# Layer 2 of a four-layer transformer kernel as a pipeline over groups: experts between the attentions of the next group, three normalisations beside the expert jobs

### What does this kernel compute?

```python
# _L2_attn_ref: 16 query heads of 8, 4 key/value heads
x = x + global_latent_attn(rmsnorm(x, norm1_w), ...)   # causal, keys and values from a latent of 32
x = x + local_gqa_attn(rmsnorm(x, norm2_w), ...)       # causal, window of 32
# _L2_ffn_ref
shared = silu(xf @ shared_w1.T) * (xf @ shared_w2.T) @ shared_w3.T      # hidden 512
scores = sigmoid(xf @ router_w.T)
_, top_idx = top_k(scores + expert_bias, 2)
h = silu(h1) * h2 * gates[:, :, None]                                   # 8 experts, hidden 128
return shared + einsum('teh,edh->td', h, w3)
# reference
x = _layernorm(x + _L2_attn_ref(x, ...))
x = _layernorm(x + _L2_ffn_ref(x, ...))
```

### What was edited?

The layer's loop is cut into parts. An iteration now runs the global attention of group g, the experts of group g-1, and the local attention of group g and its layer norm, in this order; the first iterations and the last are written out as parts of their own, and the loop covers groups 2 to 6. Inside the expert stage, between its jobs, stand the layer norm behind the experts of the group before that (`behind`), the RMS norm ahead of the local attention (`here`), and the RMS norm ahead of the next group's global attention (`ahead`). The squares of the two RMS norms are made on GpSimd, and the weight multiply that goes with the transposed result is on ScalarE. The tokens, transposed tokens and norm results that now live across stages have tiles in `probT` and `bias_t`.

```diff
@@ -1795,11 +1795,10 @@
...
-        def narrow(tag, wq, wkv, wo, latent, window):
+        def narrow(tag, xnT, wq, wkv, wo, latent, window):
...
-            xnT = bigB[:, 0, :]
...
@@ -2104,19 +2103,71 @@
...
-        def take_twice(group):
+        def flat_l2(ap):
+            return ap.rearrange("p t d -> p (t d)")
+        prob_t = probT[:, :, :, :].rearrange("p a b c -> p (a b) c")
+        bias_flat = bias_t[:, :, :].rearrange("p h s -> p (h s)")
+        xe_tok, xeT, r_l2, xn_g = as_tokens(prob_t[:, 0, :]), prob_t[:, 1, :], as_tokens(prob_t[:, 2, :]), prob_t[:, 3, :]
+        xn_l, y_l, y_g = bias_flat[:, 0:512], as_tokens(bias_flat[:, 512:1024]), as_tokens(bias_flat[:, 1024:1536])
+        def take_first():
             with nc.Block(no_gpsimd_drain=True) as block:
                 @block.vector
                 def _(dve):
-                    dve.tensor_copy(x_tok[:, :, :], x_all[:, bass.ts(group, NT), :])
+                    dve.tensor_copy(x_tok[:, :, :], x_all[:, 0:NT, :])
+        def l2_norm(group, ahead):
+            summed, stat, mean, step_s, x_done, turned, fresh = [bsem(f"l2n_{n}") for n in
+                                                                 ("summed", "stat", "mean", "step", "x", "turned", "fresh")]
+            with nc.Block(no_gpsimd_drain=True) as block:
+                @block.vector
+                def _(dve):
+                    dve.tensor_tensor(r_l2, x_all[:, bass.ts(group, NT), :], x_tok[:, :, :], ALU.add).then_inc(summed, 1)
+                    dve.wait_ge(summed, 1)
+                    for t in range(NT):
+                        dve.bn_stats(stats[:, t, :], r_l2[:, t, :]).then_inc(stat, 1)
+                    for t in range(NT):
+                        dve.wait_ge(stat, t + 1)
+                        dve.bn_aggr(mv[:, t, :], stats[:, t, :]).then_inc(mean, 1)
+                    dve.wait_ge(mean, NT)
+                    step = Chain(dve, step_s)
+                    step(dve.tensor_scalar(var_e[:, 0:NT], mv[:, 0:NT, 1], LN_EPS, None, ALU.add))
+                    rsqrt(dve, step, var_e[:, 0:NT], rstd[:, 0:NT], newton[:, 0:NT])
+                    for t in range(NT):
+                        dve.tensor_scalar(xe_tok[:, t, :], r_l2[:, t, :], mv[:, t, 0:1], rstd[:, t:t + 1],
+                                          ALU.subtract, ALU.mult).then_inc(x_done, 1)
+                @block.tensor
+                def _(pe):
+                    for t in range(NT):
+                        pe.wait_ge(x_done, t + 1)
+                        nc.tensor.transpose(bank[0][:, t * P:(t + 1) * P], xe_tok[:, t, :], ident).then_inc(turned, 1)
                 @block.scalar
                 def _(act):
-                    act.activation(acc[:, :, :], x_all[:, bass.ts(group, NT), :], ACT.Copy)
-        def l2_experts():
+                    act.wait_ge(turned, NT)
+                    act.activation(xeT, bank[0][:, :], ACT.Copy)
+                    if ahead is not None:
+                        act.wait_ge(fresh, 1)
+                @block.gpsimd
+                def _(pool):
+                    if ahead is not None:
+                        pool.wait_ge(summed, 1)
+                        pool.tensor_copy(x_tok[:, :, :], x_all[:, bass.ts(ahead, NT), :]).then_inc(fresh, 1)
+        def l2_experts(behind=None, here=False, ahead=None):
+            p_stat, p_mean, p_step, l_sq, l_step, l_normed, l_turned, l_done, g_sq, g_step, g_normed, g_turned = [
+                bsem(f"l2s_{n}") for n in ("pstat", "pmean", "pstep", "lsq", "lstep", "lnormed", "lturned", "ldone",
+                                           "gsq", "gstep", "gnormed", "gturned")]
+            chains = {}
             made, negexp, step_s, gated = bsem("l2e_made"), bsem("l2e_exp"), bsem("l2e_step"), bsem("l2e_gated")
             up, silu, hid, down = bsem("l2e_up"), bsem("l2e_silu"), bsem("l2e_hid"), bsem("l2e_down")
@@ -2133,7 +2184,7 @@
                 @block.tensor
                 def _(pe):
                     for t in range(NT):
-                        last = nc.tensor.matmul(bank[7][:, t * NE:(t + 1) * NE], xT[:, t * P:(t + 1) * P], W("l2f", "rw"), start=True, stop=True)
+                        last = nc.tensor.matmul(bank[7][:, t * NE:(t + 1) * NE], xeT[:, t * P:(t + 1) * P], W("l2f", "rw"), start=True, stop=True)
                     last.then_inc(made, 1)
                     def downs(k):
@@ -2150,10 +2201,21 @@
                     for j, (a, b_) in enumerate(jobs):
                         if j >= 2:
                             pe.wait_ge(hid, j - 1)
-                        nc.tensor.matmul(bank[2 * (j % 2)][:, :], a, xT[:, :], start=True, stop=True).then_inc(up, 1)
-                        nc.tensor.matmul(bank[2 * (j % 2) + 1][:, :], b_, xT[:, :], start=True, stop=True).then_inc(up, 1)
+                        nc.tensor.matmul(bank[2 * (j % 2)][:, :], a, xeT, start=True, stop=True).then_inc(up, 1)
+                        nc.tensor.matmul(bank[2 * (j % 2) + 1][:, :], b_, xeT, start=True, stop=True).then_inc(up, 1)
                         if j >= 4:
                             downs(j - 4)
+                        if here and j == 6:
+                            pe.wait_ge(l_normed, NT)
+                            for t in range(NT):
+                                last = nc.tensor.transpose(bank[6][:, t * P:(t + 1) * P], y_l[:, t, :], ident)
+                            last.then_inc(l_turned, 1)
+                        if ahead is not None and j == 9:
+                            pe.wait_ge(g_normed, NT)
+                            pe.wait_ge(l_done, 1)
+                            for t in range(NT):
+                                last = nc.tensor.transpose(bank[6][:, t * P:(t + 1) * P], y_g[:, t, :], ident)
+                            last.then_inc(g_turned, 1)
                     downs(NE)
                 @block.scalar
@@ -2161,6 +2223,12 @@
                     act.wait_ge(made, 1)
                     act.activation(tiny[:, 0, :], bank[7][:, 0:NT * NE], ACT.Sigmoid).then_inc(negexp, 1)
                     for j in range(len(jobs)):
+                        if here and j == 8:
+                            act.wait_ge(l_turned, 1)
+                            act.activation(xn_l, bank[6][:, :], ACT.Identity, scale=W("l2a", "n2")).then_inc(l_done, 1)
+                        if ahead is not None and j == 11:
+                            act.wait_ge(g_turned, 1)
+                            act.activation(xn_g, bank[6][:, :], ACT.Identity, scale=W("l2a", "n1"))
                         act.wait_ge(up, 2 * j + 1)
                         if j >= 2:
                             act.wait_ge(hid, j - 1)
@@ -2180,7 +2248,7 @@
                     def gate(k):
                         dve.wait_ge(down, k + 1)
                         if k == 0:
-                            step(dve.tensor_tensor(r_tok[:, :, :], v3(bank[4][:, :], NT), x_tok[:, :, :], ALU.add))
+                            step(dve.tensor_tensor(r_tok[:, :, :], v3(bank[4][:, :], NT), xe_tok, ALU.add))
                             dve.sem_inc(gated, 1)
                             return
                         for t in range(NT):
@@ -2195,13 +2263,58 @@
                     mxs, h1, h2 = top2(dve, step, sc_, NE)
                     step(dve.tensor_tensor(h1, h1, h2, ALU.add))
                     step(dve.tensor_tensor(weights_of, h1, lg, ALU.mult))
+                    def side(j):
+                        if behind is not None and j == 0:
+                            for t in range(NT):
+                                dve.bn_stats(stats[:, t, :], r_tok[:, t, :]).then_inc(p_stat, 1)
+                            for t in range(NT):
+                                dve.wait_ge(p_stat, t + 1)
+                                dve.bn_aggr(mv[:, t, :], stats[:, t, :]).then_inc(p_mean, 1)
+                        if behind is not None and j == 1:
+                            chain = Chain(dve, p_step)
+                            dve.wait_ge(p_mean, NT)
+                            chain(dve.tensor_scalar(var_e[:, 0:NT], mv[:, 0:NT, 1], LN_EPS, None, ALU.add))
+                            rsqrt(dve, chain, var_e[:, 0:NT], rstd[:, 0:NT], newton[:, 0:NT])
+                        if behind is not None and j == 2:
+                            for t in range(NT):
+                                dve.tensor_scalar(x_all[:, bass.ts(behind, NT), :][:, t, :], r_tok[:, t, :], mv[:, t, 0:1], rstd[:, t:t + 1],
+                                                  ALU.subtract, ALU.mult)
+                        if here and j == 3:
+                            chain = chains["l"] = Chain(dve, l_step)
+                            dve.wait_ge(l_sq, 1)
+                            chain(dve.tensor_reduce(var_e[:, 4:8], y_l, op=ALU.add, axis=AX))
+                            chain(dve.tensor_scalar(var_e[:, 4:8], var_e[:, 4:8], 1.0 / P, RMS_EPS, ALU.mult, ALU.add))
+                        if here and j == 4:
```

(67 more changed lines are left out.)

### What did one profiled run look like?

One profiled execution on the slowest core, in us unless ns is written; L12 is line 12 of the kernel. 1 busy time (PEld: TensorE's weight loads), 2 busy tenths in 40 slices (PEclk: granted clock), 3 DMA queues, 4 the chain that ended last, 5 costly groups with the idle time before them and its releaser, 6 DMA issues. The chain is left out here.

```text
span 4365.3 us, 67132 instructions
## 1 busy us (share of the span) xinstructions
PE 3201.5 (73%) x22126; PEld 2039.6 (47%) x22126; DVE 2678.4 (61%) x8367; ACT 1890.4 (43%) x5232; POOL 1028.6 (24%) x1265
## 2 busy tenths in 40 slices
PE   5888888567888888876686766777767667667656
PEld 3554555334555555553443444434445445445444
DVE  4756666136666665664566555656666767767666
ACT  1644554124445444443233332333356555645635
POOL 1433443034334443320000000000022112213203
PEclk9999999779999999997787787878889788888878
DMA  2000000210000000000000000000000000000000
GB/s 93 3 4 3 3 5 3 101 49 4 3 4 4 2 4 4 4 1 37 1 0 0 0 0 0 0 0 0 1 4 1 4 4 1 4 4 1 4 4 4
DMA packets 21407, 39.96 MB, mean 9 GB/s; under 512 B 2172, under 2 KB 16541, under 8 KB 19928
## 3 DMA queue, kind: packets, MB, share of 16 engines
q1 hardware_dynamic: 18792, 31.82, 2.1%
q0 software_dynamic: 2304, 4.37, 0.4%
HBM read 27.86 MB, written 8.68 MB: 8 GB/s over the span
## 5 line engine op out<-in xcount | busy, mean ns | idle before, releaser
L682 POOL TENSOR_TENSOR prob<-prob,rsum 128x512 f32<-128x512 f32 x512 | 521.8, 1040 | 828.4 <-DVE rsum L617 827.3
L530 PE MATMUL banks<-probT,bigC 128*64 128x256 f32 (+1 forms) x3072 | 396.2, 378 | 150.5 <-DVE probT L628 80.4
L492 PE MATMUL banks<-bigB,bigA 64*128 64x256 f32 (+1 forms) x3072 | 416.7, 393 | 78.5 <-ACT prob L718 32.4
L604 DVE TENSOR_REDUCE nmax<-banks 128x4 f32<-128x1024 f32 x256 | 313.3, 1224 | 126.2 <-PE banks L492 125.9
L530 PEld LDWEIGHTS banks<-probT,bigC 128*64 128x64 f32 x3072 | 199.2, 138 | 335.2 <-ACT probT L739 194.3
L492 PEld LDWEIGHTS banks<-bigB,bigA 64*128 64x128 f32 x3072 | 258.2, 196 | 203.7 <-issue 65.6
L718 ACT ACTIVATE prob<-banks,nmax,tiny 128x256 f32<-128x256 f32 x512 | 284.2, 565 | 70.2 <-DVE nmax L611 66.1
L739 ACT ACTIVATE probT<-banks 128x512 f32<-128x512 f32 (+1 forms) x384 | 213.8, 557 | 186.7 <-PE banks L509 186.4
L718 ACT ACTIVATE prob<-banks,nmax 128x256 f32<-128x256 f32 x512 | 237.9, 477 | 123.7 <-DVE nmax L604 123.6
L628 DVE COPY probT<-banks 128x512 f32<-128x512 f32 (+1 forms) x384 | 246.7, 642 | 48.5 <-PE banks L509 42.5
L509 PEld LDWEIGHTS banks<-w_const,prob 64*128 64x128 f32 x5632 | 212.3, 142 | 116.8 <-issue 95.6
(11 more groups left out here) (465 smaller groups left out, 6642.4 us busy)
## 6 DMA issues: line engine op xcount, KB each, us to landing
home_l<-in_l1f SPq DMA_DIRECT2D x1, 2321.5 KB, 12.8
bigA<-in_l0f SPq DMA_DIRECT2D x4, 578.0 KB, 4.0
bigB<-in_l0f SPq DMA_DIRECT2D x4, 578.0 KB, 5.7
home_l<-in_l2f SPq DMA_DIRECT2D x1, 2312.0 KB, 9.9
home_l0a<-in_l3a SPq DMA_DIRECT2D x1, 2120.0 KB, 10.2
home_l0a<-in_l0a SPq DMA_DIRECT2D x1, 2048.0 KB, 10.2
slots<-prob SPq DMA_DIRECT2D x2, 1024.0 KB, 6.9
bigC<-rpe_rows SPq DMA_DIRECT2D x1, 2048.0 KB, 7.7
```

The costliest lines, as they stand in the source:

```text
L492: mm = nc.tensor.matmul(bank[2 * (i % 2) + e][:, qc * S:qc * S + keys[qc]], bigA[half(e), c, b * S + qc * P:b * S + qc * P + P], keys_of(c ...
L530: mm = nc.tensor.matmul(bank[6][half(e), q0:S], bigC[:, b * SC + kc, v_col(2 * c + e):v_col(2 * c + e) + HD], probT[:, i % 2, e, kc * S:kc ...
L604: reduced = dve.tensor_reduce(nmax[:, i, :, :], banks[:, 2 * (i % 2):2 * (i % 2) + 2, :] .rearrange("p e (q t) -> p e q t", q=SC), op=ALU. ...
L682: pool.tensor_tensor(v, v, rsum[:, i, e, :].unsqueeze(2).broadcast_to([P, SC, S]), ALU.mult)\
```

### How fast was the old version?

| | |
|---|---|
| median of 3 runs | 4382.55 us (4374.87 to 4385.07) |
| the profiled execution's own time | 4367.12 us |
| its span | 4365.3 us |
| mean granted TensorE clock | 0.865 |
| PE (TensorE) busy | 3201.5 us, 73% |
| DVE (VectorE) busy | 2678.4 us, 61% |
| ACT (ScalarE) busy | 1890.4 us, 43% |
| POOL (GpSimd) busy | 1028.6 us, 24% |
| first and last Sigmoid table load of layer 2 (one a group) | 2120.2 and 3066.6 us |

### What was expected?

No engine was taken to bound layer 2, but a chain of stages in which three normalisations stand alone while other engines idle. 112 - 21 + 8 - 4 = 95 us saved gave 4288 us, between 4260 and 4324 us.

### What happened to the run time?

Change in run time: -3.4%.

The changed kernel takes 4232.67 us (median of 4 runs, 4227.18 to 4244.41) against 4382.9 us before (4374.87 to 4385.07): a ratio of 0.9664, 95% interval 0.964 to 0.9688. By the ratio that is 147 us less (137 to 158), by the medians 150.2 us. 95 us were forecast, and the time lies under the range. The profiled execution's span is 4228.2 us against 4365.3 us.

What follows compares the result with a forecast made beforehand.

Steps and rivals of the forecast that it cites:

- Norms, copies of tokens and their gaps: Layer 2: hiding seven post-norms (33 us), six first pre-norms with takes (38 us), seven second pre-norms (41 us) saves 112 us.
- The 4.4 us of the loop's turn stay.: Layer 2's loop, between iterations: the turn keeps its 4.4 us, so nothing is saved there.
- Price of the experts' side work: Layer 2's expert stages: vector work and transposes between the jobs add 3.5 us on each of six stages, 21 us.
- Faster first matmuls: Experts and local attention: TensorE no longer idles through a norm before them; 1 us a group, 8 us back.
- Seven unrolled parts: Parts beside layer 2's loop: code and semaphore clearing, less the loop turns they replace, cost 4 us.

### Why the prediction had its main step right and its sum too small

The main cause of the 147 us is that three of four normalisations left the path. With the changed order but the norms again as stages of their own, the kernel took 4337.9 us, 105 us more than the changed one (4232.7 us), and the time between layer 2's attentions and expert stages was 236.5 us instead of 128.1 us. VectorE's waits for the experts' products fell from 118.9 to 54.3 us: the norms now stand in them.

- **Norms, copies of tokens and their gaps, forecast 112 us.** Right in mechanism and about right in size. The norms alone account for 236.5 - 128.1 = 108.4 us between the stages, and with the copies back on VectorE 3.6 us came back there.
- **"The 4.4 us of the loop's turn stay." This step failed.** The turn is the way from the last instruction of one iteration to the first of the next, and only 1.7 to 1.8 us of the 4.4 were the turn; the rest was VectorE passing it late. With the kernel before cut so that a matmul is the first instruction behind the turn, and not VectorE's copy, TensorE started 1.7 us after the last vector work, and the time between the stages fell by 16.9 us over seven turns, 2.4 us each. The 2.6 us between ScalarE's start behind a turn and VectorE's stood in the trace of the kernel before (its lines are in the last section) and were read as part of the turn. In the changed kernel VectorE passes the turn 0.3 us after GpSimd, and the wait is gone.
- **Price of the experts' side work, forecast 21 us.** Too high. Without any side work, in the same order, a stage took 34.7 us; with it 37.2 us. Without the vector part alone it took 36.1 us. So it is 2.5 us a stage and not 3.5, in all 294.6 - 279.4 = 15.2 us. Against the kernel before only 8.9 us of it show, because the stages run faster.
- **Faster first matmuls, forecast 8 us.** The right direction, too small: 20.4 us. The 16 attentions take 14.1 us less, and the expert stages without side work took 6.3 us less than before (285.7 to 279.4). The granted clock of layer 2 went from 0.79 to 0.87.
- **Seven unrolled parts, forecast 4 us.** Not seen. The gap between local and global attention is 10.9 and 11.2 us where straight-line code stands in it, and 11.4 us across the turn.

By terms, layer 2 lost 139.8 us, 44.8 us more than the 95 forecast. Between the stages 134.6 us went, where 112 - 4 = 108 were forecast: of these 26.6 us more, the turn is 16.9 us, the unrolled parts 4 us, and 5.7 us are parted by no run. The side work cost 21 - 15.2 = 5.8 us less than forecast, and the faster matmuls gave 20.4 - 8 = 12.4 us more. The medians lie 150.2 us apart, not 139.8. That is the profiled executions' place among their runs: that of before took 4367.1 us, 15.8 us under its median, that of the changed kernel 4230.0 us, 2.6 us under its own. Where the other executions of before spent the 13 us is in no trace.

The clock is read from the windows of the eight local attentions. First two of the kernel before, one of 34.3 us and one of 31.0 us, then two of the changed kernel (busy time of PE, PEld, DVE, ACT and POOL, granted clock, DMA):

```profile
2485.55:2519.80 34.25, 28.51 (x156) 15.98 (x155) 22.13 (x57) 14.88 (x36) 1.43 (x1) 0.72 0.00 0
2622.89:2653.92 31.03, 25.19 (x156) 15.22 (x155) 22.02 (x57) 14.87 (x36) 1.42 (x1) 0.82 0.00 0
```

```profile
2433.51:2463.39 29.88, 24.05 (x156) 14.30 (x155) 21.92 (x57) 16.14 (x37) 1.43 (x1) 0.85 0.00 0
2662.66:2693.95 31.29, 25.45 (x156) 15.33 (x155) 22.02 (x57) 16.15 (x37) 1.43 (x1) 0.81 0.00 0
```

The same 156 matmuls take 28.51 us at a mean of 0.72 of full speed, a mix of the 2.4 GHz level and the 1.2 GHz level, and 24.05 us at 0.85. VectorE's work is the same, 22 us. Before, three of the eight ran at 0.72, and TensorE had sat idle for 4.5 us of a norm ahead of each local attention. After, none is under 0.81, and from group 1 on experts run until 1.3 to 2.5 us ahead. The Trainium skill (TensorE: Matmul & The Clock Gate, "Part 1: The HAM clock gate") says that the array's clock falls to half when TensorE has been idle and returns once it has been busy. The norm's part of the trace agrees: in the norm ahead of the one of 31.0 us, where TensorE's last product ended at 2614.9 us, the clock is 0.50, and in the attention's later part it is 1.00. But that does not set the two apart, since both begin at the half level. In the one of 34.3 us the clock falls a second time, after 3.3 us in which TensorE never paused. The norm and the later part of the one of 31.0 us, then the middle and the end of the other:

```profile
2617.40:2622.80 5.40, 2.26 (x9) 1.91 (x10) 2.95 (x14) 0.00 (x0) 1.19 (x2) 0.50 0.00 0
2634.40:2653.92 19.52, 17.58 (x124) 8.36 (x116) 13.43 (x23) 12.57 (x30) 0.00 (x0) 1.00 0.00 0
```

```profile
2497.90:2501.20 3.30, 3.30 (x16) 1.65 (x11) 1.87 (x2) 2.99 (x7) 0.00 (x0) 1.00 0.00 0
2501.30:2508.00 6.70, 6.69 (x28) 1.90 (x28) 3.72 (x6) 3.72 (x11) 0.00 (x0) 0.50 0.00 0
2508.10:2519.80 11.70, 9.87 (x80) 5.22 (x76) 7.67 (x16) 5.66 (x14) 0.00 (x0) 1.00 0.00 0
```

All three attentions at 0.72 have such a second stretch, and none of the other five has. No run shows what brings it. With the norm put back ahead of local attention, the changed order ran all eight in 30.7 to 31.2 us, so such idle time alone does not bring an attention of 34.3 us; what else it takes stays open.

### What carries over to other kernels?

Where stages are separated by short chains that leave the large engines idle, look for a stage of another group that needs nothing from them, and put the chain's steps between its jobs; 9.0 us of vector work cost 1.1 us there. Price a loop's turn for each engine by itself, from when each engine starts behind it: with VectorE's copy first the kernel before waited 4.4 us, with a matmul first 1.7 us. And count the clock: in the changed order with the norms as stages, an expert stage directly behind an attention took 34.7 us at a granted clock of 1.00, and the same stage behind a norm 36.4 us at 0.93.

### What did the runs show of the hardware?

VectorE passes a backward branch late in some loops and not in others. In the kernel before, the instruction behind the turn, by the loop's line (a range of starts ends each line, and its last is the last turn's):

```profile
L2508 ACTq MOVE  x9: 29/29/38, 2027.4 to 2976.7; - x9
L2508 DVEq MOVE  x9: 36/36/44, 2027.5 to 2979.3; - x9
```

In the changed kernel:

```profile
L2645 POOLq MOVE  x6: 29/29/38, 2241.9 to 2701.9; - x6
L2645 DVEq MOVE  x6: 36/36/44, 2242.0 to 2702.2; - x6
```

And in the changed order with norms as stages:

```profile
L2656 POOLq MOVE  x6: 29/29/38, 2257.1 to 2775.9; - x6
L2656 DVEq MOVE  x6: 36/36/44, 2257.2 to 2778.6; - x6
```

From VectorE's branch to its next instruction 2.8 to 3.1 us passed in the first and the third, 0.3 us in the changed kernel. The trace has 311 instructions of VectorE, its sequencer's among them, in one iteration of the first loop and 307 in the third; in loops with 0.3 us there were 241, 299 and 304. In the third the late start costs little, because TensorE's products come first behind the turn. The loop over layer 0's attention, which is the same in all kernels, has 286 and still shows 2.8 to 3.1 us, so the number alone doesn't decide. The Trainium skill (Runtime: NRT & Kernel Launch, "Instruction fetch mechanics") says that an engine keeps a window of two pages of instructions, and that a taken branch to a target outside it waits for the target's page to be fetched. That would fit a limit by size and position together. No run here moved a loop of one size to another place, so it stays open why VectorE isn't late in the changed loop.
